# A two-layer decoder: column groups for the score and maximum products, TensorE's heads written out, single key tiles in the last two attentions

**Profile.** The page is one execution under the profiler, slowest core; times in us unless marked ns, Lnnn a source line. Parts: engine busy times, 40 slices in busy tenths (PEclk is TensorE's granted clock), DMA queues, the critical chain, the costliest instruction groups (busy, mean ns, idle before and its releaser), DMA issues. The chain is left out here.

```text
span 3439.0 us, 57592 instructions
## 1 busy us (share of the span) xinstructions
PE 2884.3 (84%) x16958; PEld 1230.9 (36%) x16958; DVE 2254.1 (66%) x4445; ACT 1889.7 (55%) x3628; POOL 286.6 (8%) x520
## 2 busy tenths in 40 slices
PE   6899999969999999573479999986399999997581
PEld 3244444422333332331343444443123333333471
DVE  3777777558888885337648777726688888871112
ACT  5366666535777777346335666653437777775110
POOL 2000000011000000003111000000210000000103
PEclk9799999978999999786788999998669999999695
DMA  3352222121111110100033212100221111100341
GB/s 115 93 167 60 55 56 56 72 76 34 34 49 33 33 48 10 42 0 0 10 92 91 56 51 51 46 10 0 70 66 51 33 33 49 33 25 1 110 156 52
DMA packets 120193, 182.48 MB, mean 53 GB/s; under 512 B 32341, under 2 KB 89590, under 8 KB 120074
## 3 DMA queue, kind: packets, MB, share of 16 engines
q1 hardware_dynamic: 114250, 161.57, 16.6%
q10 hardware_dynamic: 4288, 15.21, 1.3%
q0 software_dynamic: 1536, 4.20, 0.4%
HBM read 147.83 MB, written 32.24 MB: 52 GB/s over the span
## 5 line engine op out<-in xcount | busy, mean ns | idle before, releaser
L979 ACT ACTIVATE x1a_probs<-x1a_scores 128x512 f32<-128x512 f32 (+1 forms) x832 | 424.4, 617 | 225.9 <-PE x1a_scores L864 225.9
L979 ACT ACTIVATE x0a_probs<-x0a_scores 128x512 f32<-128x512 f32 (+1 forms) x832 | 438.7, 599 | 197.1 <-PE x0a_scores L864 196.5
L1033 DVE TENSOR_REDUCE x1a_max_part<-x1a_ring 128x1 f32<-128x512 f32 x768 | 476.7, 683 | 86.3 <-PE x1a_ring L851 81.7
L1033 DVE TENSOR_REDUCE x0a_max_part<-x0a_ring 128x1 f32<-128x512 f32 x768 | 483.0, 684 | 73.9 <-PE x0a_ring L851 71.2
L979 ACT ACTIVATE c_mask<-a0a_scores 128x512 f32<-128x512 f32 (+3 forms) x640 | 321.2, 535 | 236.3 <-PE a0a_scores L871 147.7
L979 ACT ACTIVATE a1a_probs<-a1a_scores 128x512 f32<-128x512 f32 (+3 forms) x640 | 298.2, 542 | 199.3 <-PE a1a_scores L864 112.5
L851 PE MATMUL x1a_ring<-x1a_k_max,x1a_q_max 97*128 97x512 bf16 (+1 forms) x1024 | 322.4, 350 | 33.8 <-DMA x1a_k_max<-kx_parts 33.2
L851 PE MATMUL x0a_ring<-x0a_k_max,x0a_q_max 96*128 96x512 bf16 (+1 forms) x1024 | 323.0, 351 | 18.5 <-DMA x0a_k_max<-kx_parts 17.9
L864 PE MATMUL x1a_scores<-x1a_q_exp,x1a_k_exp 100*128 100x512 bf16 (+1 forms) x832 | 312.9, 384 | 19.0 <-ACT x1a_probs L979 9.2
L864 PE MATMUL x0a_scores<-x0a_q_exp,x0a_k_exp 99*128 99x512 bf16 (+1 forms) x832 | 310.3, 384 | 9.0 <-DMA x0a_q_exp<-x0a_max_row 4.5
L1033 DVE TENSOR_REDUCE a0a_max_part<-a0a_ring 128x1 f32<-128x512 f32 (+3 forms) x384 | 216.7, 587 | 72.5 <-PE a0a_ring L851 70.8
(11 more groups left out here) (354 smaller groups left out, 3702.4 us busy)
## 6 DMA issues: line engine op xcount, KB each, us to landing
e1x_w<-in_L_ffn_W_dram SPq DMA_DIRECT2D x16, 1024.0 KB, 8.2
c_mask<-in_mask_1x1xSxS_ff_dram ACTq DMA_DIRECT2D x4, 3202.0 KB, 20.5
q_parts<-a_parts SPq DMA_DIRECT2D x48, 128.0 KB, 1.8
k_parts<-a_parts SPq DMA_DIRECT2D x48, 128.0 KB, 1.8
a0a_q_max<-q_parts SPq DMA_DIRECT2D x16, 192.0 KB, 2.9
a0a_q_max<-q_parts SPq DMA_DIRECT2D x48, 64.0 KB, 2.7
a0a_k_max<-k_parts SPq DMA_DIRECT2D x16, 192.0 KB, 3.1
a0a_k_max<-k_parts SPq DMA_DIRECT2D x48, 64.0 KB, 2.8
```

Source lines behind the costliest of these rows:

```text
L979: act.activation(probs[(b * NG + g) % 2][kt - kts[0]][0:rows, lo:hi], scores[score_bank(n, b)][0:rows, lo - base:hi - base], ACT.Exp).then ...
L1033: dve.tensor_reduce(max_part[:, at, c:c + 1], bank[:, 0:w], op=ALU.max, axis=AX.X).then_inc(emptied, 1)
```

**Starting point.**

- median of 3 runs: 3450.7 us (3448.02 to 3451.04)
- profiled execution: its own time: 3441.19 us
- its span: 3439.0 us
- TensorE busy: 2884.3 us (84%), 16958 products
- TensorE weight load busy: 1230.9 us (36%)
- VectorE busy: 2254.1 us (66%)
- ScalarE busy: 1889.7 us (55%)
- GpSimd busy: 286.6 us (8%)
- mean granted TensorE clock: 0.903

**Reference program.**

```
x = layernorm(x + self_attention_with_distance_bias(x))   # first,  causal: softmax(q k' + rel[dist]) v
x = layernorm(x + cross_attention(x, ctx, mask))          # second, 1601 keys, mask * -1e9 (all zero here)
x = layernorm(x + quantised_gated_ffn(x))
x = layernorm(x + self_attention(x))                      # third,  causal
x = layernorm(x + cross_attention(x, ctx, padding mask))  # fourth, 1601 keys, q and k normed by head
x = layernorm(x + switch_ffn(x))                          # 8 experts, top 1
```

**Patch.** Every maximum and score product with 128 output partitions is written as four products with 32 output partitions each, one in each column group of the array (`tile_position=(0, j)`); so are the band products of the first attention and the mask product of the third. The stationary operand of each is a quarter of the former; the moving operand is the same in all four. The two transposes stay whole. TensorE's 16 heads are written out one after the other where the mask's general branch isn't taken; the other engines keep their loop. The default of `group` becomes 1, which changes the last two attentions.

```diff
-              ident_bf=None, group=2, early=(), blank=None, scan=None, plus=None, beside=(), lent=None):
+              ident_bf=None, group=1, early=(), blank=None, scan=None, plus=None, beside=(), lent=None):
...
                     for n, i in enumerate([at] if kind == "keys" else at):
-                        last = pe.matmul(bank[:, n * w:(n + 1) * w], q_max[b][0:rows_m, i * P:(i + 1) * P],
-                                         k_max[b][0:rows_m, lo:hi], start=True, stop=True, skip_group_check=True)
+                        for j in range(0, P, 32):
+                            last = pe.matmul(bank[j:j + 32, n * w:(n + 1) * w],
+                                             q_max[b][0:rows_m, i * P + j:i * P + j + 32], k_max[b][0:rows_m, lo:hi],
+                                             start=True, stop=True, skip_group_check=True, tile_position=(0, j))
...
-                    last = pe.matmul(bank[0:rows, lo - base:hi - base], k_exp[b][0:rows_e, kt * P:kt * P + rows],
-                                     q_exp[b][0:rows_e, lo:hi], start=True, stop=True)
+                    for j in range(0, rows, 32):
+                        to = min(j + 32, rows)
+                        last = pe.matmul(bank[j:to, lo - base:hi - base], k_exp[b][0:rows_e, kt * P + j:kt * P + to],
+                                         q_exp[b][0:rows_e, lo:hi], start=True, stop=True, tile_position=(0, j))
...
                             for t in range(PARTS):
-                                last = pe.matmul(bank[0:rows, x0 - base:x1 - base], flip[:, :],
-                                                 band_e[b][:, t, x0 - kt * P:x1 - kt * P], start=False,
-                                                 stop=True, skip_group_check=True)
+                                for j in range(0, rows, 32):
+                                    last = pe.matmul(bank[j:j + 32, x0 - base:x1 - base], flip[:, j:j + 32],
+                                                     band_e[b][:, t, x0 - kt * P:x1 - kt * P], start=False,
+                                                     stop=True, skip_group_check=True, tile_position=(0, j))
                     if mode == "tri" and lo == kt * P:
-                        last = pe.matmul(bank[0:rows, lo - base:lo - base + P], flip[:, :], bands[:, 0, :],
-                                         start=False, stop=True, skip_group_check=True)
+                        for j in range(0, rows, 32):
+                            last = pe.matmul(bank[j:j + 32, lo - base:lo - base + P], flip[:, j:j + 32], bands[:, 0, :],
+                                             start=False, stop=True, skip_group_check=True, tile_position=(0, j))
...
-                    per_head(steps)(pe)
+                    if general:
+                        per_head(steps)(pe)
+                    else:
+                        for h in range(H):
+                            steps(pe, h, h // 2, h % 2)
```

**Forecast.** The prediction took TensorE to set the pace in the attentions. Gains of 13 us in the first, 18 in the second, 10 in the third and 18 in the fourth made about 60 us: 3390 us, range 3310 to 3540.

**Outcome.** Change in run time: -5.3%.

The changed kernel takes 3267.98 us (3265.34 to 3269.96, 4 runs) against 3449.45 us (4 runs): a ratio of 0.9473, 95% interval 0.9457 to 0.9490, or 181 us less.

What follows compares the result with a forecast made beforehand.

Steps and rivals of the forecast that it cites:

- what the passages are worth: Second attention: passing between whole array and column groups costs 0.24 us a key tile, 13 a head; transposes pay back 0.5 us.
- four quarters of 512 columns cost what a whole product costs: Score and maximum products: four quarters running at once take 0.22 us, if 512 columns hide four weight loads.
- the price of short products: 65-column products: load and product not below 30 ns, 1.5 us a head in the second attention, about 2.6 in the first.
- the third attention: Half the passages, mostly taken back by short products; finer steps spare some waiting: 10 us gained.
- its way to the other side: TensorE fed eight instructions in 0.22 us, written-out heads fetched anew: 3 us a head on long products, about 3560 us; slower 0.31.

**Why the time fell by 181 us and the forecast said 60.**

**The main cause.** TensorE bounds all four attentions (in the kernel before it is busy for 337 to 350 of 350 us in the middle of the third and the first, and for 441 and 449 of 450 us in the fourth and the second), and each time it went from whole products to the four column groups of the products with v and back, it lost 0.24 us: 0.09 us ahead of the products with v and 0.15 us behind. With score and maximum products in column groups of the same width the loss is gone: a key tile of the second attention takes 2.61 us and not 2.85 us, and a head 33.8 us and not 36.4 us. The price belongs to the change of width: with the quarters made halves of 64 columns both losses are back and the kernel takes 3526.7 us, and with the maximum products alone made whole again it takes 3765.1 us (one run), and a whole maximum product between two score products in quarters, all bfloat16, pays 0.21 us. The Trainium skill says it in "TensorEngine Tiling (Array Packing)", Key Properties: changing the tiling mode, and not just the tile, drains TensorE. The 0.31 us and 1.00 us around the products with v, there with the whole array and with halves alike, agree. Whether the time goes into the drain itself or into a weight load (99 ns long here) that nothing hides at the change, no run tells apart.

**Right: what the passages are worth.** A passage is the way from whole products into column groups and back. The forecast took 13 of them at 0.24 us less 0.5 us for the two transposes that stay whole, 2.6 us for a head of the second attention, before it charged anything for short products. Measured: 2.6 us, and the transposes pay 0.24 us each. That four quarters of 512 columns cost what a whole product costs, 0.22 us, was right too.

**The step that failed first: the price of short products.** The forecast read from seven products of 65 columns in 0.21 us that a load and product can't take less than 30 ns, and charged 1.5 us to each head of the second and fourth attentions and 2.6 us to the first. But 512 columns take 0.22 us in the same rows, so 65 columns take 28 ns by their number alone: the row showed the streaming and no floor. After the change 28 quarters of 65 columns take the same 0.21 us, 7.5 ns each: four of them run in the time of one. Without this term the forecast is 2.6 us for a head of the second and fourth, and 3.3 us of the first; measured are 2.6, 2.5 and 2.6 us. Left out, the term raises the forecast by some 90 us, from 60 to 150 us; this was most of the miss. In the first attention 0.7 us for a head stay unexplained; 3.7 us of idle time in all, which the trace puts down to issue, are a third of it.

**The step that failed second: the third attention.** It was given 0.6 us for a head, 10 us in all: 8 passages of 0.24 us less 0.5 us, less its short products, with some waiting spared by finer steps, that is by products with v after every key tile and not after every second. Its short products cost nothing, and the finer steps spare it more: with two key tiles together again, and all else as changed, its head takes 26.6 us and not 25.1 us. 1.4 us of passages and 1.5 us of finer steps make 2.9 of the 3.1 us measured, some 40 us more than forecast over 16 heads. Over both last attentions the finer steps bring 50 us (3317.9 to 3268.0 us). In the kernel before they bring 8 us (3437.3 us), as there each added step is a passage more. The waiting that they spare is seen in the kernel before: in the third attention TensorE stands idle for 13 of 350 us, and with the finer steps alone for 1 us.

**Not seen at all: what the written-out heads are for.** The forecast gave them no term of their own; they stood only in its way to the other side, that feeding eight instructions in 0.22 us, fetched anew, would be too slow. In straight code it isn't. But with TensorE's heads put back into their loop of two heads a round, the changed kernel takes 3412.7 us, and 145 of the 181 us are gone: at each of 20 jumps back TensorE stands still for 3 to 5 us and then runs at a lower clock for a while (0.50 for 10.1 us behind one of them, 0.83 on average over 10.3 us behind another), 7.2 us for a jump. The loop of before has the same jumps without the loss, and written out it takes the same time (ratio 0.9998). What differs is the length of the body: 868 to 1032 loads and products there for two heads, by attention, and 2020 to 2676 with quarters (products and their loads in the profiles; waits and register instructions not counted). With whole products and six heads in a round, 2600 to 3100 loads and products, the gap is there again, 2.9 to 4.0 us in three attentions, and the kernel before becomes 27 us slower with four jumps. The long bodies are fetched again in each round: the queue for instruction code moves 5.9 MB with the quarters looped and 5.0 MB with them written out, though the looped program is the shorter one, while in the second attention of the kernel before it moves nothing from 960 to 1310 us. The Trainium skill, "Runtime: NRT & Kernel Launch", Instruction fetch mechanics, states that TensorE's instruction memory holds 2048 instructions, in blocks of 256, and that a taken branch to a target outside a window of two pages has to wait for a DMA fetch of it. The traces agree with the size as far as they go: no gap and no fetch up to 1032, a gap from 2020 on; no run here looks between the two. With a window of two such pages they don't agree, as bodies of 868 to 1032 are kept whole. By the size in that section the change without written-out heads would have been forecast with a loss at each jump.

So the account is: equal widths bring some 130 us (3449.5 to 3317.9 us, with two key tiles together in the last two attentions) and finer steps on top of them some 50 us, if the code is straight; the written-out heads bring none of it by themselves, but keep 145 us of it from being lost at the jumps. The kernel before took 3443 to 3449 us beside the different runs, so each of these parts is good to about 5 us.

**What to carry to other kernels.**

- On TensorE, look at the distance between starts where products of different column width meet: 0.09 us going in and 0.15 us coming out, times the number of such places, was most of the 181 us that this kernel gained: some 130 us came with the equal widths alone. If some products need narrow column groups, try their neighbours in groups of the same width; halves of 64 columns beside quarters of 32 didn't do.
- Before a loop's body is made longer, by splitting instructions or by unrolling in part, count what it holds: a jump was free at up to 1032 loads and products and cost some 7 us at 2020 and more. Then either keep the body short or write it all out.
- Don't read a floor for an instruction from a row whose spacing its own columns explain.

**What the runs showed of the hardware that was not expected.**

- Products in different column groups overlap down to a mean spacing of 7.5 ns for a load and product of 65 columns; 39,150 products, 2.3 times as many as before, cost no time by their number that could be seen in the second attention.
- A gap of 3 to 5 us at a jump costs about as much again afterwards, 7.2 us in all; part of it is the clock: 10.1 us at a granted clock of 0.50 behind one gap, 9.8 us at 0.56 behind another, 10.3 us at 0.83 behind a third.
- The four column groups needn't stay in step. A score product of the last key tile, 65 keys, has three parts only, of 32, 32 and 1 output partitions, and leaves the fourth group free. The next maximum product starts 0.01 us later, before the three parts have ended.

```profile
923.15 0.39 PE L868 MATMUL x0a_scores<-x0a_q_exp,x0a_k_exp 99*32 99x512 bf16 x3
923.16 0.59 PE L852 MATMUL x0a_ring<-x0a_k_max,x0a_q_max 96*32 96x512 bf16 x5
```
